# A macaron block (FFN, attention, FFN): stacking of q and k in four transfers of 48 rows, rows of the maximum in two transfers, and a new order of pieces on every engine

**Trace summary.** How to read it: one execution, slowest core, us unless ns; L and a number is a source line. 1 busy time by engine, 2 the same in 40 slices (tenths; PEclk the granted TensorE clock), 3 DMA queues, 4 the chain that set the end, 5 groups by cost and what they waited for, 6 DMA issues and landing times.

```text
span 3749.0 us, 100987 instructions
## 1 busy us (share of the span) xinstructions
PE 3279.6 (87%) x34852; PEld 2127.6 (57%) x34852; DVE 3160.0 (84%) x7634; ACT 2855.8 (76%) x4147; POOL 1937.8 (52%) x3099
## 2 busy tenths in 40 slices
PE   0578999999999998999999999999989999999875
PEld 0345566666556665666556665666656666566543
DVE  6467988888889888899888888999889999888764
ACT  2356888888888887888888887888878888887652
POOL 2433555555555555555545555555545555555334
PEclk9689999999999999999999999999999999999987
DMA  1011111111011111110111111011111110111100
GB/s 40 6 35 35 37 40 36 35 35 40 28 39 40 40 34 34 37 40 29 38 41 38 34 36 36 29 38 41 40 34 35 37 40 29 37 40 36 36 8 10
DMA packets 128512, 128.68 MB, mean 34 GB/s; under 512 B 26976, under 2 KB 111328, under 8 KB 127968
## 3 DMA queue, kind: packets, MB, share of 16 engines
q1 hardware_dynamic: 127968, 121.79, 10.2%
HBM read 70.32 MB, written 50.33 MB: 32 GB/s over the span
## 4 chain that ended last, share of the span: by engine, by line
PE 66%; DVE 16%; issue 7%; ACT 5%; POOL 2%; SPq 2%; DMA 1%; DVEq 0%; ACTq 0%; POOLq 0%
PE s L593 19%; PE mix L765 13%; PE mix L593 8%; PE pv_bank L693 7%; PE s L624 4%; PE s L607 4%; DVE s_max L1049 4%; ACT probs L839 3%; PE trb L660 3%; DVE h L1059 2%; PE pv_bank L701 1%; DVE h_lift L1077 1%; PE tra L670 1%; PE s L630 1%; DVE h_scale L1110 1%
## 5 line engine op out<-in xcount | busy, mean ns | idle before, releaser
L839 ACT ACTIVATE probs<-s,cst 128x1024 f32<-128x1024 f32 (+1 forms) x768 | 743.2, 968 | 299.8 <-PE s L630 296.2
L1049 DVE TENSOR_REDUCE s_max<-s 128x2 f32<-128x1024 f32 (+3 forms) x1024 | 815.5, 817 | 97.4 <-PE s L613 91.3
L765 PE MATMUL mix<-wd_p,hz 128*128 128x256 f16 (+1 forms) x4608 | 601.5, 282 | 11.7 <-issue 4.9
L593 PE MATMUL s<-wg_p,hz 128*128 128x352 f16 x3072 | 555.4, 318 | 42.3 <-ACT probs L839 37.9
L552 POOL TENSOR_TENSOR h_scaled<-h,h_rec 128x704 f32<-128x704 f32 x256 | 354.6, 1385 | 415.3 <-DVE h_mul_lo L1115 415.3
L593 PE MATMUL s<-wu_p,hz 128*128 128x352 f16 x3072 | 509.9, 316 | 15.8 <-DVE s_max L1049 14.8
L765 PEld LDWEIGHTS mix<-wd_p,hz 128*128 128x128 f16 (+1 forms) x4608 | 423.8, 100 | 139.6 <-issue 64.6
L518 POOL TENSOR_TENSOR z_parts<-z_q,z_mul_hi 128x256 f16<-128x256 f16 x256 | 159.0, 621 | 648.6 <-DVE z_q L1071 648.6
L624 PE MATMUL s<-q_rows,k_rows 50*128 50x512 f16 (+3 forms) x2048 | 322.7, 303 | 117.8 <-ACT probs L839 94.3
L607 PE MATMUL s<-k_rows,q_rows 48*128 48x512 f16 (+3 forms) x2048 | 346.6, 307 | 86.1 <-issue 39.2
L593 PEld LDWEIGHTS s<-wu_p,hz 128*128 128x128 f16 x3072 | 295.1, 99 | 202.1 <-DVE s_max L1049 35.6
(11 more groups left out here) (165 smaller groups left out, 7509.2 us busy)
## 6 DMA issues: line engine op xcount, KB each, us to landing
q_rows<-bounce SPq DMA_DIRECT2D x384, 64.0 KB, 2.3
k_rows<-bounce SPq DMA_DIRECT2D x384, 64.0 KB, 2.3
x_in<-in_L_attn_x_dram SPq DMA_DIRECT2D x128, 128.0 KB, 2.0
bounce<-q_parts SPq DMA_DIRECT2D x64, 256.0 KB, 2.0
bounce<-k_parts SPq DMA_DIRECT2D x64, 256.0 KB, 2.1
out_dram<-y_out SPq DMA_DIRECT2D x128, 128.0 KB, 1.7
q_rows<-m_hi SPq DMA_DIRECT2D x512, 1.0 KB
q_rows<-m_lo SPq DMA_DIRECT2D x512, 1.0 KB
```

The lines of the kernel that those rows point to most:

```text
L593: last = pe.matmul(out_ap, lhs(c, a, k), rhs(c, b, k), start=(c == 0 and n == 0), stop=(c == chunks - 1 and n == 2))
L765: last = pe.matmul(mix[:, 0:D], hz[0:f_rows[c], st.s % 2, 2 * c + a, :], wd_p[0:f_rows[c], c, b, :], start=(c == 0 and p == 0), stop=(c == ...
L839: act.activation(probs[:, p % 4, :, first:first + wide], s2[:, :, 0:wide], ACT.Exp, scale=score_mul).then_inc(exp_done, 1)
L1049: last = dve.tensor_reduce(s_max[:, n % 2, :].rearrange("p (a i) -> p a i", i=TILES)[:, :, i], s1[:, :, at:at + (i + 1) * P], X_AXIS, ALU.max)
```

**Timings so far.**

- time, median of 3 runs: 3760.8 us (3760.72 to 3763.21)
- profiled execution: 3750.76 us, span 3749.0 us
- TensorE (PE) busy: 3279.6 us, 87%
- VectorE (DVE) busy: 3160.0 us, 84%
- ScalarE (ACT) busy: 2855.8 us, 76%
- GpSimd (POOL) busy: 1937.8 us, 52%
- mean granted TensorE clock: 0.968
- DMA: 128.68 MB in 128512 packets, 34 GB/s

**Task.**

```python
def fp4_quant_dequant(x):                       # blocks of 16 along the last dim
    scale = jnp.maximum(jnp.max(jnp.abs(xb), axis=-1, keepdims=True) / 6.0, 1e-12)
    q = _GRID[jnp.searchsorted(_MID, jnp.abs(xb / scale))] * jnp.sign(xb) * scale

def fp4_linear(x, w):
    return jnp.einsum('bsk,nk->bsn', fp4_quant_dequant(x), fp4_quant_dequant(w))

def _L0_attn_ref(x, W_Q, W_K, W_V, W_o):
    Q, K, V = (heads(W_Q), heads(W_K), heads(W_V))
    scores = jnp.einsum('bhqd,bhkd->bhqk', Q, K) / D_HEAD ** 0.5 + causal
    probs = jax.nn.softmax(scores, axis=-1)
    out = jnp.einsum('bhqk,bhkd->bhqd', probs, V)
    return out.transpose(0, 2, 1, 3).reshape(B, S, D_MODEL) @ W_o

def _L0_ffn_ref(x, w_gate, w_up, w_down):       # 256 -> 704 -> 256
    h = jax.nn.silu(fp4_linear(x, w_gate)) * fp4_linear(x, w_up)
    return fp4_linear(h, w_down)

x = x + 0.5 * ffn(layernorm(x))
x = x + attention(layernorm(x))
x = x + 0.5 * ffn(layernorm(x))
```

**Change tried.** Transfers: `bounce` now has three blocks of parts per half (high, high, low for q; high, low, high for k), written by two stores; the columns of the q and k weights are reordered when they are prepared, so that lanes of 8 heads lie as (c, d, h). One transfer then fills 48 rows of 4 heads with contiguous runs, two transfers for each half of q or k where there were six. The two extra rows of the maximum go in one transfer each for both heads of a pair, where there were two each. Order: the lists of pieces of all engines and `Plan.ORDER` are new. z_scale, z_rec and h_rec have two buffers, and a_moments has one more wait.

```diff
--- before.py
+++ after.py
@@ -72,8 +72,9 @@
     def __mul__(self, n):
         return Count(self.base * n, self.slope * n, self.turn)
 
-    def half(self):
-        return Count(self.base // 2, self.slope // 2, self.turn)
+    def share(self, ways):
+
+        return Count(self.base // ways, self.slope // ways, self.turn)
 
     @property
     def value(self):
...
@@ -94,9 +95,9 @@
         "Q1": (15, 1, 1), "K1": (16, 1, 1), "S1": (14, 8, 1), "M": (15, 8, 1), "S2": (16, 8, 1), "PV": (18, 4, 2),
         "OT": (19, 4, 2), "OPT": (26, 4, 1), "OP": (27, 4, 1),
     }
-    ORDER = [("OT", 4), ("E", 4), ("Q1", 4), ("K0", 4), ("V1", 3), ("K1", 4), ("GO", 4), ("G", 4), ("OPT", 4), 
-             ("Q0", 4), ("C", 4), ("E1", 3), ("U", 4), ("S2", 3), ("OP", 3), ("ET", 3), ("PV", 3), ("M", 3), 
-             ("V0", 3), ("S1", 3)]
+    ORDER = [("OP", 2), ("ET", 2), ("V1", 2), ("PV", 2), ("M", 2), ("S1", 2), ("OT", 2), ("V0", 2), ("E", 2), 
+             ("K1", 2), ("GO", 2), ("G", 2), ("OPT", 2), ("Q0", 2), ("K0", 2), ("Q1", 2), ("E1", 1), ("C", 2), 
+             ("U", 2), ("S2", 1)]
     PERIOD = 32
 
     def __init__(self, NB):
...
@@ -223,7 +231,9 @@
 
     plan = Plan(NB)
 
-    bounce = nc.dram_tensor("bounce", (2, 2, P, 2, SEQ), F16, kind="Internal").ap()
+    BOUNCES, STACKS = 2 * 16, 2 * 16
+    bounce = nc.dram_tensor("bounce", (2, 2, 3, P, SEQ), F16, kind="Internal").ap()
...
@@ -354,6 +368,14 @@
 
         def by_block(ap):
             return ap.rearrange("p (b o) -> p b o", o=BLOCK)
+
+        def by_head(ap, g):
+
+            return ap[:, g * P:(g + 1) * P].rearrange("p (h c d) -> p c d h", c=2, d=DH)
+
+        def by_lane(ap, g):
+
+            return ap[:, g * P:(g + 1) * P].rearrange("p (c d h) -> p c d h", c=2, d=DH)
 
         def source(st, name):
...
@@ -413,30 +435,30 @@
                 sp.dma_start(x_in[:, t, :], x[0, t * P:(t + 1) * P, :]).then_inc(x_loaded[t], 16)
 
 
-            sp.wait_ge(made, 12)
+            sp.wait_ge(made, 13)
 
             def settle():
 
-                sp.wait_ge(made, 12)
+                sp.wait_ge(made, 13)
 
             def send(st, half, a):
                 name = "QK"[a] + str(half)
                 if st.has(name):
                     sp.wait_ge(mix_free, (st.n("mix", name) + 1).value)
                     settle()
-                    sp.dma_start(bounce[a, half], (q_parts, k_parts)[a][:, :, :]).then_inc(bounced[a][half], 16)
+                    parts, extra = (q_parts, k_parts)[a], 2 * a
+                    sp.dma_start(bounce[a, half, 1 - a:3 - a].rearrange("r p t -> p r t"), parts[:, :, :]).then_inc(bounced[a][half], 16)
+                    sp.dma_start(bounce[a, half, extra], parts[:, 0, :]).then_inc(bounced[a][half], 16)
 
             def spread(st, half, a):
 
                 name = "QK"[a] + str(half)
                 if st.has(name):
-                    sp.wait_ge(bounced[a][half], ((st.n(name) + 1) * 16).value)
+                    sp.wait_ge(bounced[a][half], ((st.n(name) + 1) * BOUNCES).value)
                     settle()
-                    for r, part in enumerate(((0, 0, 1), (0, 1, 0))[a]):
-                        for c in range(2):
-                            at = 64 * c + DH * r
-                            sp.dma_start((q_rows, k_rows)[a][at:at + DH, 4 * half:4 * half + 4, :],
-                                         bounce[a, half].rearrange("(h c d) l t -> l c d h t", c=2, d=DH)[part, c]).then_inc(stacked[a][half], 16)
+                    for c in range(2):
+                        sp.dma_start((q_rows, k_rows)[a][64 * c:64 * c + K1, 4 * half:4 * half + 4, :],
+                                     bounce[a, half].rearrange("r (c d h) t -> c r d (h t)", c=2, d=DH)[c]).then_inc(stacked[a][half], 16)
 
             def rows(st):
                 if st.has("M"):
@@ -444,34 +466,32 @@
                     sp.wait_ge(trb_free, (st.n("trb", "M") + 1).value)
                     settle()
                     for r, m in ((K1, m_hi), (K1 + 1, m_lo)):
-                        for a in range(2):
-                            sp.dma_start(q_rows[64 * a + r:64 * a + r + 1, p, :].rearrange("o (i t) -> o i t", t=P),
-                                         m[TILES * a:TILES * (a + 1), :]).then_inc(m_rows, 16)
+                        sp.dma_start(q_rows[r:64 + r + 1:64, p, :], m[:, :]).then_inc(m_rows, 16)
 
             def io(st):
                 if st.has("E"):
                     which, b, t = st.tile("E")
                     if which == 0 and b + 1 < NB:
 
-                        sp.wait_ge(mix_free, (st.n("mix", "E") + 1).value)
+                        sp.wait_ge(down_free, (st.n(down_group, "E") + 1).value)
                         settle()
                         sp.dma_start(x_in[:, t, :], x[st.batch(b + 1), t * P:(t + 1) * P, :]).then_inc(x_loaded[t], 16)
                     if which == 1:
-                        sp.wait_ge(mix_free, (st.n("mix", "E") + 1).value)
+                        sp.wait_ge(down_free, (st.n(down_group, "E") + 1).value)
                         settle()
                         sp.dma_start(out[st.batch(b), t * P:(t + 1) * P, :], y_out[:, t % 2, :]).then_inc(y_stored[t % 2], 16)
 
             def step(st):
+                spread(st.back(2), 1, 0)
+                send(st.back(2), 0, 1)
                 send(st.back(2), 0, 0)
+                spread(st.back(2), 0, 1)
+                send(st.back(2), 1, 1)
                 rows(st.back(1))
-                spread(st.back(3), 1, 0)
                 spread(st.back(2), 0, 0)
-                send(st.back(1), 0, 1)
-                spread(st.back(1), 0, 1)
+                spread(st.back(2), 1, 1)
                 io(st.back(2))
-                send(st.back(1), 1, 1)
                 send(st.back(1), 1, 0)
-                spread(st.back(1), 1, 1)
 
             run(sp, step)
             for c in range(2):
...
@@ -563,12 +583,13 @@
                     root(rstd[:, g, :], g, a_stats, a_eps, a_rstd, a_shift, st.n("N"))
 
             def step(st):
-                h_rescale(st.back(1))
-                z_rescale(st.back(1))
-                z_root(st.back(1))
-                z_normal(st.back(1))
-                a_root(st.back(1))
                 h_normal(st)
+                h_rescale(st)
+                z_rescale(st)
+                z_normal(st)
+                a_root(st)
+                z_root(st)
+
             run(pool, step)
...
@@ -640,7 +661,7 @@
                         for a in range(2):
                             name = "QK"[a] + str(half)
                             w = st.back(gap(name, "S1") + p)
-                            pe.wait_ge(stacked[a][half], ((w.n(name) + 1) * 96).value)
+                            pe.wait_ge(stacked[a][half], ((w.n(name) + 1) * STACKS).value)
                     s1_round(st, u)
 
             def by_key(st, u):
@@ -648,7 +669,7 @@
                     if u == 0:
 
                         pe.wait_ge(silu_done, (st.n("before", "S2") * NCH).value)
-                        pe.wait_ge(m_rows, ((st.n("S2") + 1) * 64).value)
+                        pe.wait_ge(m_rows, ((st.n("S2") + 1) * ROWS).value)
                     s2_round(st, u)
 
             def turn_h(st):
...
@@ -783,30 +804,31 @@
                              lambda c, b, k: wu_p[:, c, b, u * CH:(u + 1) * CH], KD).then_inc(up_full, 1)
 
             def step(st):
-                by_key(st.back(4), 1)
-                turn_o(st.back(4))
-                down(st.back(4))
-                by_query(st.back(4), 1)
-                by_key(st.back(4), 2)
-                qk(st.back(4), 1, 0)
-                qk(st.back(4), 0, 1)
-                vee(st.back(3), 1)
-                qk(st.back(4), 1, 1)
-                turn_go(st.back(4))
-                qk(st.back(4), 0, 0)
-                gate(st.back(4), 0)
-                by_query(st.back(4), 2)
-                turn_h(st.back(3))
-                gate(st.back(4), 1)
-                up(st.back(4), 0)
-                up(st.back(4), 1)
-                by_key(st.back(3), 0)
-                project(st.back(3))
-                turn_hz(st.back(3))
-                values(st.back(3))
-                turn_m(st.back(3))
-                vee(st.back(3), 0)
-                by_query(st.back(3), 0)
+                project(st.back(2))
+                turn_hz(st.back(2))
+                vee(st.back(2), 1)
+                values(st.back(2))
+                turn_m(st.back(2))
+                by_query(st.back(2), 0)
+                by_key(st.back(2), 1)
+                turn_o(st.back(2))
+                vee(st.back(2), 0)
+                down(st.back(2))
+                by_query(st.back(2), 1)
+                by_key(st.back(2), 2)
+                qk(st.back(2), 1, 1)
+                turn_go(st.back(2))
+                qk(st.back(2), 0, 0)
+                qk(st.back(2), 0, 1)
+                qk(st.back(2), 1, 0)
+                turn_h(st.back(1))
+                by_query(st.back(2), 2)
```

(167 more changed lines are left out.)

12 lines of the change are left out of this document (6 added, 6 removed).

**Forecast.** TensorE was taken to bound the kernel past the start, with VectorE close behind. Terms of -10 - 65 - 20 + 40 + 20 = -35 us, with some 25 us more from a shorter chain, made -60 us: 3700 us, range 3620 to 3780.

**After the run.** Slower: a run takes 9.4% more time than it did.

The kernel after takes 4113.7 us (median of 4 runs, 4111.2 to 4123.3) against 3762.0 us (4 runs) before it on the same chip: ratio 1.0938, 95% interval 1.0919 to 1.0957. It is 9.4% slower; 3700 us, range 3620 to 3780, was predicted.

The account below looks back on a forecast made before the run.

Parts of the forecast that it names:

- The transfers give little: -10 us: Row transfers and stackings in fewer issues, one more bounce store: -10 us, as TensorE waited for a stacking only 18.1 us.
- The second store to `bounce`: Stores ahead of the stackings: one more store to the bounce, counted within the -10 us for all transfers.
- The rows of the maximum: Transfers of the maximum's extra rows: four issues become two, counted within the -10 us for all transfers.
- The exponential's wait: ScalarE, copy of h before the SiLUs: table load and exponential start about 1 us sooner, at most 86 us, taken as -65.
- The score round before the gate products: TensorE: third score round, now before the gate products, fills part of their 37.9 us wait for the exponentials: -20 us.
- The products of V directly before those of down: Shared bank, tiles 0 and 1: ScalarE must copy V out first, behind an exponential; 1.2 us in 32 batches, +40 us.
- The 20 us for VectorE's changed order: VectorE: its changed order gives back an estimated 20 us, entered as +20 in the sum.
- The 25 us that a shorter chain was to take off unnamed waits: Scores to exponential, once per step: the shorter chain takes some 25 us more from waits the other terms do not name.
- The strongest way to the other side: Shared-bank traffic stalls TensorE 3 us or more per batch, VectorE the new limit, 3790 us; chance of slower 0.20.

Follow-up runs that it names:

- run 235: Not a run label: in "Over the whole run 235 of the 256 pieces", 235 counts GpSimd's z_parts pieces that overlap an h_lift by more than 0.3 us.

**Why the prediction was wrong.**

**Main cause.** 3700 us was forecast, 60 us faster; measured were 4113.7 us, 352 us slower. The transfers that fill q_rows and k_rows (the stackings) were changed from six of 16 rows to two of 48, and the source of those walks parts first (3 x 16 x 4096 bytes). They ran on three of the 16 DMA engines: during a pair of them the DMA share is 0.19, three packets are under way at a time, and the rate is 78 GB/s. The pair took 6 to 7 us, and the rows of the maximum, queued behind one, landed as much as 7.5 us after their issue. The scores of the next step wait for both: TensorE's waits before the two score products for transfers (those that name one, and those that name nothing) rose from 79.6 to 292.4 us, and its busy time by 107 us, as its mean clock fell from 0.968 to 0.927. Cutting each transfer into three of 16 rows, with the rest of the change kept, took the kernel from 4114 to 3816 us; making the 48 rows one contiguous dimension, still in two transfers, to 3853 us. So 298 of the 352 us are this. It isn't the new order: with the old order and the new transfers the kernel took 4055 us, with the new order and the old transfers 3778.5 us. The Trainium skill, page "DMA: Bandwidth & Descriptors", section "Why a DMA increments its semaphore by 16 and not by 1", says that the number of engines is the largest up to 16 that divides the slowest dimension (above size 1) of both sides; with 3 and 48 that is 3, and the trace agrees (0.19 of 16 engines), as it does for 48 with 48 (a share of 0.96).

Point by point:

- "The transfers give little: -10 us" was the step that failed. With the new order kept, the change of the transfers cost 335 us (3778.5 to 4113.7). The step counted issues, and took from 18 us of waits in the old trace that landing times don't matter. Those 18.1 us were only the waits that name a stacking; with the ones before the same products that name no releaser or the rows they were 79.6 us. And the size of a wait says how much can be gained from faster transfers, not how much slower ones cost. The new access pattern was not read for how it spreads: the same 384 KB for each half of q or k, fewer issues, and a landing time that the trace of before could not hold, since there the outermost dimension was 16 lanes. The second store to `bounce`, counted in the same -10 us, cost about 45 us together with the new layout and the weight columns (3771 to 3816 us).
- The rows of the maximum, in two transfers where there were four, stood in the same -10 us. Put into the kernel before alone they gave 3711 us, 1.4% faster; in the new order a third of a per cent. By the timelines SyncE then issues the stacking behind them 1.24 us after the first row transfer instead of 2.64 us, and TensorE's waits for transfers fell from 79.6 to 44.2 us. That the issue time does it, and not a quicker landing of the rows, is likely but not shown.
- The exponential's wait: an earlier copy of h was to take 65 us off the 94.3 us that TensorE waits for the exponentials before the second score round. With the new order and the old transfers that wait measured 32.4 us, 62 us less, and of the 241 table loads before exponentials 187 stand right behind a SiLU and one behind the copy, where 140 stood behind the copy. So the term was right in mechanism and size, as far as the whole order shows it; the copy alone was not moved in a run.
- The score round before the gate products was to take 20 us off 37.9 us; with the new order and the old transfers that wait went to 0.9 us, 37 us less.
- The products of V directly before those of down, in the bank that both use, were to cost 40 us. TensorE waited 24.7 us for the copy of V (35 places).
- Two costs of the order had no term. With the old transfers, TensorE's waits for GpSimd's h_parts rose from 45.0 to 104.7 us, and waits for the shared bank after the output projection came to 35.7 us before down and 25.9 us before the other products of that bank, where before they were 5.2 us in all. The 20 us for VectorE's changed order stood for such things, and were too few. The 25 us that a shorter chain was to take off unnamed waits can't be read off: those for transfers fell by 41.8 us (79.6 to 37.8), and those of the scores by query for VectorE's maximum rose by 14.7 us (22.0 to 36.7). So the order came out at +0.5% (3778.5 us) where about -50 us was forecast.
- The strongest way to the other side was the shared bank: stalls of 3 us or more per batch, VectorE as the new limit, 3790 us. For the order alone the first half of it was near: with the old transfers, waits for the release of that bank rose from 14.4 to 87.7 us, 2.3 us in each of 32 batches, and the kernel took 3778.5 us. They stood behind VectorE's sum after the output projection and ScalarE's copy of V, not behind late Q and K (26.2 us more, before the output projection, name no releaser), and VectorE did not become the limit (busy for 84% of that kernel's span, as before). Shorter waits elsewhere balanced most of it. For the 352 us it is not the cause: 335 of them come on top, from the transfers.

The sum, in ratios to the kernel before, each step added to the last: new order 1.0047; with the maximum's rows in two transfers 1.0014; with the new bounce layout, second store and weight columns 1.0130; with the 48 rows in one transfer 1.0938. In microseconds these steps are about +17, -8, +45 and +298.

**What to carry to other kernels.**

When transfers are merged, read the outermost dimension of both sides, and not only bytes and issues: a leading 3 (parts) put 192 KB on three engines, a leading 48 on all (DMA shares of 0.19 and 0.96). In a trace it shows as a flat DMA share of 3/16 while the engine that waits is idle. And a small wait in a trace bounds what faster transfers can give, not what slower ones cost. Small transfers ahead of an urgent one count as well: two issues for the rows of the maximum instead of four gave 1.4% in the old order and 0.3% in the new one, the only step of this change that paid.

**What the runs showed of the hardware.**

GpSimd's pieces for z took nearly twice as long in the new order, for the same work: the median of z_parts (high) went from 0.615 to 1.132 us and of z_scaled from 0.621 to 1.202 us. Timeline of the kernel after:

```profile
1915.99 0.89 DVE L1109 SCALAR_TENSOR_TENSOR h_lift<-h_abs,h_scaled 128x704 f32<-128x704 f32 x1
...
1916.22 1.13 POOL L538 TENSOR_TENSOR z_parts<-z_q,z_mul_hi 128x256 f16<-128x256 f16 x1 [1.33 <-DVE z_q L1103]
...
1917.32 0.62 POOL L538 TENSOR_TENSOR z_parts<-z_q,z_mul_lo 128x256 f16<-128x256 f16 x1
```

The slow piece overlaps VectorE's h_lift, which reads two SBUF operands; the next one, beside instructions of VectorE with at least one operand in PSUM, takes 0.62 us. Over the whole run 235 of the 256 pieces overlap an h_lift by more than 0.3 us and take 1.13 us in the median, and the 17 that overlap none take 0.62 us. z_scaled is slow beside h_q, which reads two SBUF operands too: 1.20 us in 235 places. In the old order h_lift came before z_q, and the piece ran mostly beside reductions from PSUM, at 0.61 us; but the five z_scaled that fell beside h_q there took 1.20 us as well. The Trainium skill, page "GPSIMD Engine Reference", section "1. Specifications", names this contention ("with two SBUF inputs"); the trace agrees, with 0.5 us added for 0.66 us of overlap. That it causes the longer waits for h_parts was not tried.
